# The shared expert's token units: one paired short unit and four others, or five units of whole tiles in token order

**Profile.** One profiled execution on the slowest core, in us unless ns is written; L12 is line 12 of the kernel. 1 busy time (PEld: TensorE's weight loads), 2 busy tenths in 40 slices (PEclk: granted clock), 3 DMA queues, 4 the chain that ended last, 5 costly groups with the idle time before them and its releaser, 6 DMA issues.

```text
span 1651.3 us, 21263 instructions
## 1 busy us (share of the span) xinstructions
PE 1419.6 (86%) x6461; PEld 1067.6 (65%) x6462; DVE 840.2 (51%) x1730; ACT 367.8 (22%) x703; POOL 475.4 (29%) x350
## 2 busy tenths in 40 slices
PE   0294666999899999379998999999999988989996
PEld 0293324788544444237776578888888877878885
DVE  7895478655322222463668755555555542323332
ACT  1021213211111111242222322223223111212221
POOL 0380511153134444101111026423232112333432
PEclk9999888999999999689999999999999998999998
DMA  2267003300765554600000304566655578666443
GB/s 53 59 109 148 0 0 122 129 21 15 265 174 90 90 96 87 196 21 0 1 0 1 135 20 151 180 222 206 224 187 191 196 300 275 177 178 181 79 74 44
DMA packets 90596, 193.87 MB, mean 117 GB/s; under 512 B 30128, under 2 KB 34096, under 8 KB 87216
## 3 DMA queue, kind: packets, MB, share of 16 engines
q1 hardware_dynamic: 70448, 151.19, 27.5%
q0 software_dynamic: 20096, 42.02, 14.0%
HBM read 112.24 MB, written 77.87 MB: 115 GB/s over the span
## 4 chain that ended last, share of the span: by engine, by line
PE 61%; DMA 20%; DVE 11%; issue 4%; SPq 1%; ACT 1%; POOL 1%; POOLq 0%; DVEq 0%; ACTq 0%
PE ps L1457 21%; PE ps L1520 21%; DMA h_rows<-moe_scratch 12%; DMA out<-moe_scratch 6%; PE ps L1984 5%; PE ps L401 3%; DVE held L454 2%; PE ps L510 1%; PE ps L2009 1%; PE ps L729 1%; PE ps L1956 1%; PE ps L730 1%; PE ps L1557 1%; PE ps L2040 1%; PE ps L2035 1%
## 5 line engine op out<-in xcount | busy, mean ns | idle before, releaser
L1520 PE MATMUL ps<-moe_rounded 128*128 128x512 f32 (+2 forms) x1800 | 384.8, 360 | 0.0
L1520 PEld LDWEIGHTS ps<-moe_rounded 128*128 128x128 f32 x1800 | 311.7, 189 | 55.4 <-issue 0.3
L1234 DVE SCALAR_TENSOR_TENSOR held<-ps,moe_scratch,held 128x512 f32<-128x512 f32 (+1 forms) x255 | 183.7, 746 | 204.5 <-PE ps L1457 200.0
L1457 PE MATMUL ps<-moe_expert_parts,moe_rows_parts 128*128 (+1 forms) x1320 | 261.7, 351 | 4.3 <-DVE moe_rows_parts L1242 1.6
L1457 PE MATMUL ps<-moe_rounded 128*128 128x512 f32 (+3 forms) x885 | 236.8, 393 | 12.8 <-DVE held L1234 6.4
L1457 PEld LDWEIGHTS ps<-moe_expert_parts,moe_rows_parts 128*128 128x128 f32 (+1 forms) x1320 | 221.2, 191 | 18.6 <-issue 5.1
L1457 PEld LDWEIGHTS ps<-moe_rounded 128*128 128x128 f32 (+2 forms) x885 | 146.0, 170 | 66.7 <-DVE held L1234 15.1
L1584 PE MATMUL ps<-moe_experts,moe_scratch 128*128 x320 | 145.9, 599 | 1.5 <-ACT moe_scratch L1424 0.9
L1248 DVE TENSOR_TENSOR moe_scratch<-moe_scratch,ps 128x256 f32<-128x256 f32 (+1 forms) x80 | 37.7, 471 | 210.6 <-ACT moe_scratch L1438 210.6
L1335 POOL TENSOR_TENSOR moe_split_parts<-moe_scratch,moe_split_parts 128x704 fp32r<-128x704 f32 (+2 forms) x48 | 85.6, 1790 | 184.4 <-ACT moe_split_parts L1413 183.3
L1254 DVE TENSOR_SCALAR moe_scratch<-ps,moe_scratch 128x512 f32<-128x512 f32 x80 | 60.1, 751 | 146.8 <-PE ps L1610 42.4
(11 more groups left out here) (295 smaller groups left out, 1633.7 us busy)
## 6 DMA issues: line engine op xcount, KB each, us to landing
moe_expert_parts<-expert_parts SPq DMA_DIRECT2D x8, 3840.0 KB, 14.4
expert_parts<-moe_split_parts SPq DMA_DIRECT2D x32, 704.0 KB
moe_scratch<-in_ffn_gate_up SPq DMA_DIRECT2D x32, 352.0 KB, 4.3
xn_rows<-moe_xn SPq DMA_DIRECT2D x2, 4096.0 KB, 12.8
moe_experts<-in_ffn_gate_up SPq DMA_DIRECT2D x8, 1024.0 KB, 6.3
expert_parts<-moe_split_parts SPq DMA_DIRECT2D x8, 1024.0 KB
moe_scratch<-in_ffn_sh_gate_up SPq DMA_DIRECT2D x15, 512.0 KB
tokens<-sb SPq DMA_DIRECT2D x64, 64.0 KB
```

Of the source, the lines that this page charges most:

```text
L1234: v.scalar_tensor_tensor(out=hb[0:rows, t, :], in0=ps[0:rows, 4 + r % 3, :], scalar=sg[0:rows, t:t + 1], in1=hb[0:rows, t, :], op0=ALU.mul ...
L1457: mm = t.matmul(out, lhs(k, x), rhs(k, y), start=(k == 0 and i == 0), stop=(k == ks - 1 and i == 2))
L1520: mm = t.matmul(unit_banks(unit)[j], weights(k, x, j), xT[y][:, k, unit_cols(unit)], start=(k == 0 and i == 0), stop=(k == KD - 1 and i == 2))
```

**Timings so far.**

- time, median of 3 runs: 1651.69 us (1651.45 to 1652.29)
- the profiled execution: 1653.06 us, span 1651.3 us
- TensorE matmul busy: 1419.6 us, 86% of the span
- VectorE busy: 840.2 us, 51%
- ScalarE busy: 367.8 us, 22%
- GpSimd busy: 475.4 us, 29%
- mean granted TensorE clock: 0.961
- share of the chain that ended last, gate and up (L1520): 21%
- the same, L1457 (shared down, scores, FFN1's routed experts): 21%

**Computes.**

```python
# FFN0: 512 hidden columns of the shared expert; FFN1: 1408
shared = jax.nn.silu(xf @ sh_gate.T) * (xf @ sh_up.T) @ sh_down.T          # FFN0
sh = jax.nn.silu(x @ sw_gate) * (x @ sw_up); shared_out = sh @ sw_down     # FFN1
return routed + sigmoid(x @ shared_gate) * shared_out
```

**Patch.** The five units become tiles 0 to 3, 4 to 6, 7 to 9, 10 to 12 and 13 to 16: 512, 384, 384, 384 and 400 columns, in token order. No unit is paired; each has its own 24 steps and hands its down products to the unit behind it. The number of matmuls stays as it was (120 for gate and up and 51 for down in a block). All units alternate between two sets of banks and buffers, and the down products use banks 4, 5 and 7 in turn (4, 5, 6 before). The order of the steps on ScalarE and VectorE follows; in the first block the rank matmuls stand at step 8 of unit 1 and the routing's three groups of VectorE steps behind the low parts of units 0, 1 and 2. The result of a block's last unit has five tiles (three before).

```diff
-NU = NQ + 1
-RC = P + NB
+UNITS = ((0, 1, 2, 3), (4, 5, 6), (7, 8, 9), (10, 11, 12), (13, 14, 15, 16))
+NU = len(UNITS)
+ADDED = (4, 5, 7)
+RANK_BANK = 6
...
-    ACT_STEPS = [("part", 0), ("part", 1), ("silu", 0), ("silu", 1), ("hi", 0), ("hi", 1), ("part", 2), ("silu", 2), ("hi", 2), ("part", 3), ("split", 0),
-                 ("part", 4), ("silu", 3), ("hi", 3), ("silu", 4), ("part", 5), ("hi", 4)]
-    DVE_STEPS = [("early", 4), ("mul", 0), ("mul", 1), ("late", 4), ("lo", 0), ("lo", 1), ("early", 1), ("mul", 2), ("late", 1),
-                 ("lo", 2), ("early", 2), ("split", 0), ("mul", 3), ("late", 2), ("lo", 3), ("early", 3), ("mul", 4), ("late", 3), ("lo", 4)]
+    ACT_STEPS = [("part", 0), ("silu", 0), ("hi", 0), ("part", 1), ("silu", 1), ("hi", 1), ("part", 2), ("silu", 2), ("hi", 2), ("part", 3), ("split", 0),
+                 ("silu", 3), ("hi", 3), ("part", 4), ("silu", 4), ("hi", 4), ("part", 5)]
+    DVE_STEPS = [("early", 4), ("mul", 0), ("late", 4), ("lo", 0), ("early", 0), ("mul", 1), ("late", 0), ("lo", 1), ("early", 1), ("mul", 2), ("late", 1), ("lo", 2),
+                 ("early", 2), ("split", 0), ("mul", 3), ("late", 2), ("lo", 3), ("early", 3), ("mul", 4), ("late", 3), ("lo", 4)]
...
     def unit_cols(m):
-        if m == 0:
-            return slice(NTOK - RC, NTOK)
-        return slice((m - 1) * QC, min(m * QC, NTOK - RC))
...
+        return slice(UNITS[m][0] * P, min((UNITS[m][-1] + 1) * P, NTOK))
...
+    def unit_tiles(m, late):
+        return UNITS[m][2:] if late else UNITS[m][:2]
+
+    def unit_banks(u, m):
+
+        p = 2 * ((u + m) % 2)
+        return ps[:, p, 0:unit_width(m)], ps[:, p + 1, 0:unit_width(m)]
...
+    def units_but_one(b, m):
+
+        return b * NU + m - 1
...
-        ROUTING = {("mul", 1): segments, ("lo", 1): slots_of, ("early", 1): tile_slots if split_w else tile_experts}
+        ROUTING = {("lo", 0): segments, ("lo", 1): slots_of, ("lo", 2): tile_slots if split_w else tile_experts}
...
-            for m in range(1, NU):
-                units = (0, 1) if m == 1 else (m,)
-                for x in units:
-                    if not (is_first(b) and x < 3):
-                        t.wait_ge(mulr, unit_before(b, x))
-
-                if m > 1:
-                    before = [(b, u, tile) for tile in unit_tiles(m - 1)]
+            for m in range(NU):
+                if not (is_first(b) and m < 2):
+                    t.wait_ge(mulr, units_but_one(b, m))
+
+                if m:
+                    behind = [(b, u, m - 1, tile) for tile in UNITS[m - 1]]
                 elif is_first(b):
-                    before = []
+                    behind = []
                 else:
-                    before = [(b - 1, 1 - u, tile) for tile in unit_tiles(NU - 1)]
+                    behind = [(b - 1, 1 - u, NU - 1, tile) for tile in UNITS[NU - 1]]
                 step = 0
                 for j in range(2):
                     for k in range(KD):
                         for i, (x, y) in enumerate(PARTS):
-                            for unit in units:
-                                mm = t.matmul(unit_banks(unit)[j], weights(k, x, j), xT[y][:, k, unit_cols(unit)],
-                                              start=(k == 0 and i == 0), stop=(k == KD - 1 and i == 2))
-                                if j == 1 and k == KD - 1 and i == 2:
-                                    mm.then_inc(gu, 1)
+                            mm = t.matmul(unit_banks(u, m)[j], weights(k, x, j), xT[y][:, k, unit_cols(m)],
+                                          start=(k == 0 and i == 0), stop=(k == KD - 1 and i == 2))
                             step += 1
-                            if before and step in (16, 20):
-                                down(*before.pop(0))
-                for args in before:
+                            if step == 2 * KD * len(PARTS):
+                                mm.then_inc(gu, 1)
+                            if behind and step in (16, 20):
+                                down(*behind.pop(0))
+                            if m == 1 and step == 8 and is_first(b):
+                                ranks()
+                for args in behind:
                     down(*args)
-                if m == 1 and is_first(b):
-                    ranks()
...
-            if is_first(b) and r == 2:
-                t.wait_ge(rt, RANKED)
-            if r >= 3:
-                t.wait_ge(acc, b * T + r - 2)
+            if tile >= 3:
+                t.wait_ge(acc, b * T + tile - 2)
```

More of the change, by code:

```diff
@@ L780, in ffn_layer @@
     whl = r.take(2, 2, SGW + D)
-    hid, hidc = r.take(2, 2, QC), r.take(2, RC)
+    hid = r.take(2, 2, QC)
     assert r.at == g.high_at
@@ L785, in ffn_layer @@
     scT = g.high[0:NE + 1, w.at - g.high_at:w.at - g.high_at + NTOK]
-    sil, silc = w.take(2, QC), w.take(RC)
+    sil = w.take(2, QC)
     if split_w:
@@ L799, in ffn_layer @@
         xgT, esil, ehid, ehT = b.take(2, KD, P), b.take(2, F), b.take(2, F), b.take(2, NF, P)
-    a = Arena(g.high, max(b.at, w.at - 2 * QC - RC + NTOK), g.high_at)
+    a = Arena(g.high, max(b.at, w.at - 2 * QC + NTOK), g.high_at)
     ey = a.take(2, D)
@@ L978, in sync @@
         for q in range(NQ):
-            sp.wait_ge(acc, (NSH - 1) * T + max(unit_rank(t) for t in range(4 * q, 4 * q + 4)) + 1)
+            sp.wait_ge(acc, (NSH - 1) * T + 4 * q + 4)
             sp.dma_start(hd_rows[1:SEQ, 4 * q:4 * q + 4], hb[:, 4 * q:4 * q + 4, :]).then_inc(hst, 16)
@@ L1031, in unit_cols, with unit_sil, unit_hid @@
     def unit_cols(m):
-        if m == 0:
-            return slice(NTOK - RC, NTOK)
-        return slice((m - 1) * QC, min(m * QC, NTOK - RC))
[L1036 to L1050, removed]
+        return slice(UNITS[m][0] * P, min((UNITS[m][-1] + 1) * P, NTOK))
     def unit_width(m):
         return unit_cols(m).stop - unit_cols(m).start
[L1055 to L1063, removed]
+    def unit_tiles(m, late):
[3 more added lines that the diff above has]
+        return ps[:, p, 0:unit_width(m)], ps[:, p + 1, 0:unit_width(m)]
+    def unit_sil(u, m):
+        return sil[:, (u + m) % 2, 0:unit_width(m)]
+    def unit_hid(u, m, part):
+        return hid[:, (u + m) % 2, part, 0:unit_width(m)]
+    def units_but_one(b, m):
+        return b * NU + m - 1
     def is_last(b):
@@ L1143, in vector @@
         upto = lg.rearrange("p t e -> p (t e)").rearrange("p (e t) -> p e t", e=NE)
-        in_tile = ps[:, 6, 256:256 + T * NE].rearrange("p (e t) -> p e t", e=NE)
+        in_tile = ps[:, RANK_BANK, 256:256 + T * NE].rearrange("p (e t) -> p e t", e=NE)
         def segments():
@@ L1151, in segments @@
             v.wait_ge(rp, T + 1)
-            c.link(v.tensor_tensor_scan(upto.rearrange("p e t -> p (e t)"), anew.rearrange("p e t -> p (e t)"), ps[:, 6, 256:256 + T * NE], 0.0, ALU.mult, ALU.add))
+            c.link(v.tensor_tensor_scan(upto.rearrange("p e t -> p (e t)"), anew.rearrange("p e t -> p (e t)"), ps[:, RANK_BANK, 256:256 + T * NE], 0.0, ALU.mult, ALU.add))
             c.link(v.tensor_scalar(cni, upto[:, :, T - 1], float(P - 1), None, ALU.add))
             c.link(v.tensor_tensor(upto, upto, in_tile, ALU.subtract))
-            v.tensor_tensor(mm8, ps[:, 6, 64:64 + T * NE].rearrange("p (t e) -> p t e", e=NE), upto.rearrange("p e t -> p t e"), ALU.add).then_inc(rt, 1)
+            v.tensor_tensor(mm8, ps[:, RANK_BANK, 64:64 + T * NE].rearrange("p (t e) -> p t e", e=NE), upto.rearrange("p e t -> p t e"), ALU.add).then_inc(rt, 1)
             c.link(v.tensor_scalar(cni, cni, 7, None, ALU.arith_shift_right))
@@ L1211, in block @@
                     v.wait_ge(silr, b * NU + m + 1)
-                    v.tensor_tensor(unit_sil(m), unit_sil(m), unit_banks(m)[1], ALU.mult).then_inc(mulr, 1)
+                    v.tensor_tensor(unit_sil(u, m), unit_sil(u, m), unit_banks(u, m)[1], ALU.mult).then_inc(mulr, 1)
                 elif what == "lo":
                     v.wait_ge(hir, b * NU + m + 1)
-                    v.tensor_tensor(unit_hid(m, 1), unit_sil(m), unit_hid(m, 0), ALU.subtract).then_inc(hidr, 1)
+                    v.tensor_tensor(unit_hid(u, m, 1), unit_sil(u, m), unit_hid(u, m, 0), ALU.subtract).then_inc(hidr, 1)
                 elif what == "split":
@@ L1228, in adds @@
             for t in tiles:
-                rows, r = tile_rows(t), unit_rank(t)
-                v.wait_ge(dn, b * T + r + 1)
+                rows = tile_rows(t)
+                v.wait_ge(dn, b * T + t + 1)
                 if not is_first(b):
-                    v.wait_ge(acc, b * T + r + 1 - (T - 4 if m == NU - 1 else T))
-                v.scalar_tensor_tensor(out=hb[0:rows, t, :], in0=ps[0:rows, 4 + r % 3, :], scalar=sg[0:rows, t:t + 1],
+                    v.wait_ge(acc, b * T + t + 1 - (T - 4 if m == NU - 1 else T))
+                v.scalar_tensor_tensor(out=hb[0:rows, t, :], in0=ps[0:rows, ADDED[t % 3], :], scalar=sg[0:rows, t:t + 1],
```

(49 more changed lines are left out.)

**Outcome.** Run time went down by 1.5%.

The kernel after takes 1627.26 us (median of 4 runs, 1625.83 to 1629.86), the kernel before 1651.99 us (4 runs): a ratio of 0.9851, interval 0.9834 to 0.9868, or 24.7 us less. The forecast was 1638 us, so the direction held and the size was missed: the range ended at 1630 us.

The account below looks back on a forecast made before the run. The prediction took TensorE to bound the shared expert: 1.05 us saved a block, 15.8 us in 15 blocks, less 2 us for small waits, gave 1638 us from 1651.99 us before, range 1630 to 1647 us.

Parts of the forecast that it names:

- The main cause: Shared expert, gate and up: each 144-column matmul costs 111 ns where its columns are worth 66 ns, 45 ns lost.
- the sum: Matmul distances over a shared-expert block's 24 steps: 23.6 us before, 22.55 us after; 15.8 us saved in 15 blocks.
- I take 2 us off for these: Deduction of 2 us from the saving for small waits: shorter units before down products, first block's routing in shorter units.
- The prediction's way to slower: Shared expert: 1.85 us weight split delays down products in full, a block loses 0.8 us net, 1664 us; chance 0.07.

**Why the prediction was right in direction and too small.**

**The main cause held.** The prediction said that TensorE is the limit in the shared expert, that a matmul of 144 columns costs 111 ns where its columns are worth 66, and that five units of at least 384 columns, without this loss on 24 matmuls, save 1.05 us in each block of 128 hidden columns, 15.8 us in 15 blocks. That is the main cause of the measured 24.7 us: the new units with their order of steps, the routing placed as before, took 17.5 us off the shared stages (from a mixture layer's first gate matmul to the first transposition of its routed rows, both layers, one trace of each kernel), 555.3 to 537.8 us, and with the routing spread in both kernels 17.6 us. The steady block went from 35.90 to 34.65 us: 1.05 us from the sum as forecast, 0.2 us from smaller delays.

**Why 144 columns are dear.** A short unit by itself, not paired, still starts its matmuls about 110 ns apart, and with 64 weight columns in place of 128 they start 66 ns apart. So neither the pairing nor a fixed cost of an instruction is to blame: with 128 weight columns the starts come no closer than about 111 ns, and by an estimate fewer than some 240 moving columns (111 / 0.455) don't cover that. Units of 256 and 272 columns started 120 and 126 ns apart; nothing between 144 and 256 was run. That the loading of the weights is what takes the 111 ns is argued: the run with 64 weight columns also halved the rows of the result. The Trainium skill, page "TensorE: Matmul & The Clock Gate", section "LDWEIGHTS (loading the stationary operand)", gives a load in ns as its columns divided by 1.2, by which an estimate is 107 ns for 128; the 111 ns here agree.

**The step that failed** was "I take 2 us off for these", the term for small waits: the routing in the first blocks was counted in it as a small loss, on the ground that it is packed into shorter units. Its new place was a gain of 8.5 us, the opposite sign. With only the routing's steps spread over three units the kernel before took 1643.4 us, 8.5 us less; with only these steps put back together the kernel after took 1636.6 us, and its shared stages grew by 8.6 us. Before, all three groups stood within one unit's time, 10 us of VectorE's small steps with only two adds among them; TensorE waited 4.57 us in FFN1's first block for a bank, and its clock was then granted at 0.50 (1.2 GHz) for some 5 us. The timeline of the kernel before showed both, the wait and the adds behind the routing; the prediction read the steady block and summed only that. The sum's 15.8 us, the routing's 8.5 and some 2 us of smaller delays in the steady blocks make up the 26.1 us by which the shared stages shrank; the time fell by 24.7 us.

**The feared waits stayed small.** The prediction's way to slower was VectorE's weight split of 1.85 us delaying the down products of the shorter units. In the steady block the delay behind the split is some 0.2 us in both kernels, and all that the block after has over its sum is 0.24 us, less than the 0.44 before. The largest such wait, 1.75 us, stands in FFN1's first block, where the routing's last group precedes the split. The fear was sound for shorter units still: with 512, 512, 512, 256 and 272 columns the sum is nearly equal, but TensorE waits 0.80 us for the low parts in a steady block, and the kernel took 1637.5 us.

**Left open:** why the steady block's small delays fell by 0.2 us. The trace puts most of it, 0.15 us, in the twelve down matmuls that stood behind the paired units (2.94 us where 12 x 232.5 ns are 2.79); no run isolates it.

**What to carry to other kernels.**

Read a matmul's price from start to start for each width, and look for the width under which it stops falling; cut the moving side so that no unit lies under it, and as evenly as the banks allow, since each unit's window must also hold the work that other engines do behind it. Before placing side work on an engine that frees another's buffers, sum the steps that stand before its next release: 10 us within one unit's time cost up to 8.5 us of the end more than the same steps spread over three. Read the first block of a loop as carefully as the steady one, and price a wait of TensorE together with the clock behind it.

**What the runs showed of the hardware that was not expected.**

A wait of 4.57 us on TensorE was followed by a granted clock of 0.50 (1.2 GHz), and 16 matmuls of 512 columns took 5.29 us in place of 3.72 us; a wait of 4.48 us in another run was followed by 0.71 on average, while after a wait of 1.75 us the clock stayed at 1.00. So the wait of 4.57 us cost some 2 us beyond itself (1.6 us on the 16 matmuls and 0.6 us on the three before them). The length of the wait alone doesn't decide: with 64 weight columns in the short unit, waits of 1.76 us were followed by a clock of 0.50 for 3.4 us in some blocks and by 1.00 in others, and a block with the slow stretch took 38.0 us where its neighbour took 36.4. What decides, no run shows. A weight load's record lasts 188 ns although loads follow one another at about 111 ns: like the matmul's, the record's length is not its price.
